# One tower layer with 64 experts: the last group's w2 in three loads per slot, the last rows' stores in five, and idle products around the last dispatch turns

**Trace summary.** The page is one execution under the profiler, slowest core; times in us unless marked ns, Lnnn a source line. Parts: engine busy times, 40 slices in busy tenths (PEclk is TensorE's granted clock), DMA queues, the critical chain, the costliest instruction groups (busy, mean ns, idle before and its releaser), DMA issues.

```text
span 294.5 us, 6342 instructions
## 1 busy us (share of the span) xinstructions
PE 241.9 (82%) x2577; PEld 152.0 (52%) x2577; DVE 167.6 (57%) x495; ACT 102.8 (35%) x255; POOL 62.7 (21%) x78
## 2 busy tenths in 40 slices
PE   1967889999999999998989959688774773789990
PEld 1945566687877878556245434344331331344450
DVE  6786969789897975863345644355440440535302
ACT  1014565757668585723223350020200200200211
POOL 4748785866404000000100000000000000000000
PEclk9999799999999999998699995899996897999997
DMA  4579287674970000099599999999999999999916
GB/s 82 163 174 340 41 297 207 244 253 139 342 300 3 3 1 2 2 382 414 174 350 381 424 423 408 421 419 411 417 422 413 417 420 411 416 422 398 383 39 214
DMA packets 22077, 82.26 MB, mean 279 GB/s; under 512 B 2560, under 2 KB 8416, under 8 KB 17952
## 3 DMA queue, kind: packets, MB, share of 16 engines
q1 hardware_dynamic: 18192, 78.37, 68.0%
q0 software_dynamic: 2208, 2.56, 4.3%
q10 hardware_dynamic: 1648, 0.94, 1.2%
HBM read 80.09 MB, written 1.77 MB: 278 GB/s over the span
## 4 chain that ended last, share of the span: by engine, by line
PE 44%; DMA 33%; DVE 12%; ACT 5%; issue 3%; SPq 1%; DVEq 0%; ACTq 0%
PE psum L493 38%; DMA ring<-in_L_ffn_w_dram 32%; PE psum L272 5%; DVE late L883 2%; DVE ring L878 2%; ACT ring L1304 2%; DVE hidden L1180 1%; DMA ring<-in_mask_BS_i_dram 1%; ACT late L1421 1%; ACT ring L1291 1%; DVE late L910 1%; DVE late L1085 1%; DVE hidden L963 1%; DVE late L956 1%; DVE hidden L888 1%
## 5 line engine op out<-in xcount | busy, mean ns | idle before, releaser
L493 PE MATMUL psum<-late 32*128 32x192 f32 (+5 forms) x608 | 60.7, 326 | 15.1 <-DVE hidden L1180 10.2
L493 PE MATMUL psum<-ring 128*32 128x128 f32 (+5 forms) x908 | 62.1, 322 | 5.7 <-ACT ring L1304 2.4
L493 PEld LDWEIGHTS psum<-late 32*128 32x128 f32 (+3 forms) x608 | 44.1, 188 | 33.6 <-DVE hidden L1180 12.8
L493 PEld LDWEIGHTS psum<-ring 128*32 128x32 f32 (+3 forms) x908 | 42.6, 147 | 18.5 <-issue 6.7
L493 PE MATMUL psum<-ring,group_slots 128*32 128x384 f32 x384 | 38.7, 559 | 11.7 <-DMA ring<-in_L_ffn_w_dram 11.0
L493 PE MATMUL psum<-ring,late 128*32 128x384 f32 (+2 forms) x428 | 45.4, 500 | 1.5 <-ACT late L1427 1.4
L1180 DVE TENSOR_TENSOR hidden<-hidden,psum 128x384 f32<-128x384 f32 x60 | 29.2, 550 | 26.4 <-PE psum L493 26.1
L1199 DVE COPY late<-psum 128x384 f32<-128x384 f32 x8 | 7.9, 983 | 48.6 <-PE psum L493 48.6
L878 DVE SCALAR_TENSOR_TENSOR ring<-ring,late 128x512 f32<-128x512 f32 x48 | 31.7, 701 | 6.8 <-ACT ring L1304 5.7
L487 POOL COPY group_slots<-slots_t 64x192 f32<-64x192 f32 (+1 forms) x16 | 5.5, 346 | 134.0 <-PE psum L493 87.2
L493 PEld LDWEIGHTS psum<-ring,group_slots 128*32 128x32 f32 x384 | 14.3, 124 | 35.1 <-issue 33.5
(11 more groups left out here) (121 smaller groups left out, 224.2 us busy)
## 6 DMA issues: line engine op xcount, KB each, us to landing
ring<-in_L_ffn_w_dram SPq DMA_DIRECT2D x58, 1152.0 KB, 10.8
ring<-in_L_ffn_w_dram SPq DMA_DIRECT2D x8, 576.0 KB, 6.0
late<-in_L_ffn_w_dram SPq DMA_DIRECT2D x2, 1152.0 KB, 9.0
out_dram<-hidden SPq DMA_DIRECT2D x4, 384.0 KB, 3.8
late<-in_L_tok_tok_table_dram,late POOLq DMA_INDIRECT x16, 3.4
ring<-in_L_tok_type_table_dram SPq DMA_DIRECT2D x1, 192.0 KB, 3.1
pos_type_table<-ring SPq DMA_DIRECT2D x1, 192.0 KB, 1.9
ring<-in_L_attn_Wq_dram SPq DMA_DIRECT2D x2, 96.0 KB
```

The source lines that it names most:

```text
L493: return pe.matmul(to, of, by, start=start, stop=stop, skip_group_check=True)
```

**Starting point.**

| | before |
|---|---|
| median of 3 runs | 297.69 us (294.92 to 298.63) |
| profiled execution, its own time | 296.2 us |
| its span in the profile | 294.5 us |
| PE busy | 241.9 us (82%) |
| DVE busy | 167.6 us (57%) |
| ACT busy | 102.8 us (35%) |
| DMA, mean over the span | 279 GB/s, 82.26 MB |
| chain that ended last | PE 44%, DMA 33%, DVE 12%, ACT 5% |

**Task.**

```
h = layernorm(tok_table[x] + pos_table[x] + type_table[types])       # 16 x 128 tokens, 192 wide
h = h + linear_attention(layernorm(h))                                # 12 heads
x = l2norm(layernorm(h));  logits = x @ l2norm(phi)                    # 64 experts, one slot each
d = softmax(logits over the 128 tokens);  c = softmax(logits over the experts)
xs = einsum('bmd,bmn->bnd', x, d)                                     # slots: dispatch
ys = gelu(einsum('bnd,ndh->bnh', xs, w1) + b1) @ w2 + b2              # w1: 64 x 192 x 768, w2: 64 x 768 x 192
out = h + einsum('bnd,bmn->bmd', ys, c)                               # combine
```

**Change tried.** The w2 of each slot of the last group comes in three loads, of three, two and one of its six rows, all slots' first parts ahead of their second and third; the products wait for each part where it is first used. The first store of the output, of two couples, is split in two, each behind its own ScalarE copy. Three idle products of 256 columns are put in: before the last but one dispatch turn, after it, and after the last one. The diff, whole:

```diff
--- before.py
+++ after.py
@@ -35,6 +35,8 @@
 FIRST = 3
 FILL = 3
 TINY = 1e-36
+
+PARTS = ((0, 3), (3, 5), (5, KT2))
 
 
 
@@ -229,7 +231,7 @@
         group_ready = sem("group_ready")
         vec_step = sem("vec_step")
         w1_loaded = [sem(f"w1_loaded{k}") for k in range(SLOTS)]
-        w2_loaded = [[sem(f"w2_loaded{half}_{k}") for k in range(SLOTS)] for half in range(2)]
+        w2_loaded = [[sem(f"w2_loaded{half}_{k}") for k in range(SLOTS)] for half in range(len(PARTS))]
         w1_used = sem("w1_used")
         w2_used = sem("w2_used")
         h_copied = sem("h_copied")
@@ -347,9 +349,9 @@
             def load_w2(slot, pair):
                 sp.dma_start(w2_slot(slot), w2_pairs[pair]).then_inc(w2_loaded[0][slot], 16)
 
-            def load_w2_half(slot, pair, half):
-                t = slice(half * (KT2 // 2), (half + 1) * (KT2 // 2))
-                sp.dma_start(w2_slot(slot)[:, :, t, :], w2_pairs[pair][:, :, t, :]).then_inc(w2_loaded[half][slot], 16)
+            def load_w2_part(slot, pair, part):
+                t = slice(*PARTS[part])
+                sp.dma_start(w2_slot(slot)[:, :, t, :], w2_pairs[pair][:, :, t, :]).then_inc(w2_loaded[part][slot], 16)
 
             for slot in range(EARLY_SLOT):
 
@@ -391,24 +393,28 @@
                             continue
                         load_w2(slot, i * SLOTS + slot)
                 else:
-                    for half in range(2):
+                    for part in range(len(PARTS)):
                         for slot in own:
-                            if half:
-                                sp.wait_ge(w2_loaded[0][slot], 16 * (i + 1))
+                            if part == 0:
+                                sp.wait_ge(w1_loaded[slot], 16 * (i + 1))
                             else:
-                                sp.wait_ge(w1_loaded[slot], 16 * (i + 1))
-                            load_w2_half(slot, i * SLOTS + slot, half)
-
-            for half in range(2):
-                for scalar in (True, False):
-                    c = couple(4 * half + (0 if scalar else 2))
-                    if scalar:
-                        sp.wait_ge(finished, 2 * (half + 1))
-                    else:
-                        sp.wait_ge(added, (NG - 1) * NC + 2 * (half + 1))
-                    sp.dma_start(out[J * c:J * (c + 2)].rearrange("b m d -> m b d"), hidden[:, J * c:J * (c + 2), :])\
-                        .then_inc(out_stored, 16)
-            sp.wait_ge(out_stored, 16 * 4)
+                                sp.wait_ge(w2_loaded[0][slot if part == 1 else SLOTS - 1], 16 * (i + 1))
+                            load_w2_part(slot, i * SLOTS + slot, part)
+
+            for n in range(2):
+                sp.wait_ge(finished, n + 1)
+                c = couple(n)
+                sp.dma_start(out[J * c:J * (c + 1)].rearrange("b m d -> m b d"), hidden[:, J * c:J * (c + 1), :])\
+                    .then_inc(out_stored, 16)
+            for half, scalar in ((0, False), (1, True), (1, False)):
+                c = couple(4 * half + (0 if scalar else 2))
+                if scalar:
+                    sp.wait_ge(finished, 2 * (half + 1))
+                else:
+                    sp.wait_ge(added, (NG - 1) * NC + 2 * (half + 1))
+                sp.dma_start(out[J * c:J * (c + 2)].rearrange("b m d -> m b d"), hidden[:, J * c:J * (c + 2), :])\
+                    .then_inc(out_stored, 16)
+            sp.wait_ge(out_stored, 16 * 5)
 
         @block.gpsimd
         def _(pool):
@@ -721,9 +727,12 @@
             turn_xn(LAST)
             keep_busy(3, 2 * P)
             logits(LAST)
+            keep_busy(0, 2 * P)
             turn_dispatch(LAST - 1)
+            keep_busy(0, 2 * P)
             slots(LAST - 1)
             turn_dispatch(LAST)
+            keep_busy(0, 2 * P)
             slots(LAST)
             keep_busy(0, 2 * P)
 
@@ -831,12 +840,13 @@
                     pe.wait_ge(y_ready, g)
                 add_b2(g)
                 for t in range(KT2):
-                    if t == KT2 // 2 and g == NG - 1:
+                    part = [p[0] for p in PARTS].index(t) if t in [p[0] for p in PARTS] else None
+                    if part == 1 and g == NG - 1:
                         rows_under(g, 4)
                         rows_under(g, 5)
-                    if t == 0 or t == KT2 // 2 and g == NG - 1:
+                    if part == 0 or part is not None and g == NG - 1:
                         for k in range(GP):
-                            pe.wait_ge(w2_loaded[0 if t == 0 else 1][GP * u + k], 16 * (i + 1) if t == 0 else 16)
+                            pe.wait_ge(w2_loaded[part][GP * u + k], 16 * (i + 1) if part == 0 else 16)
                     if t in (0, 4):
                         pe.wait_ge(act_ready, 2 * g + (1 if t == 0 else 2))
                     for k in range(GP):
```

**Effect.** Run time went down by 0.71%.

| | before | after |
|---|---|---|
| median of 20 runs | 297.62 us (294.92 to 299.08) | 294.92 us (293.71 to 296.64) |
| ratio | | 0.9929, 95% interval 0.9907 to 0.9951 |
| profiled execution, its span | 294.5 us | 292.3 us |
| PE busy | 241.9 us | 244.6 us |

The kernel became 0.7% faster, between 1.5 and 2.8 us by the interval. The executions also lie closer together: 2.9 us from the lowest to the highest, 4.2 us before. All ratios here leave out executions more than 1.5% above the fastest of their kernel and so flatter a kernel with many long ones; medians, means and ranges have them all.

A forecast was written before the change was run, and what follows sets the result against it. Bound around 140 us by work order: last slots, first group's w1 products, then the weight stream. 297.69 - 1.1 - 0.35 = 296.2 us, said as 296.4 because the clock may hold only in part; range 294.4 to 298.7 us.

The forecast's parts named there:

- The clock kept at 2.4 GHz frees the ring 2.1 us sooner: First expert group's 48 w1 products: 4.08 instead of 6.17 us, so ring and whole weight stream move 2.1 us sooner.
- The idle products delay the slots by 1.0 us: Router's last slots: three added products of 0.60 us each, partly hidden in TensorE's gaps, should delay them some 1.0 us.
- the 1.8 us: Before the last slots: the three idle products of 256 columns, 0.60 us each, of which some 1.0 us should delay.
- 1.1 us: Middle of the kernel: the gain if the clock holds; 1.0 us lost if it falls all the same.
- Loading w2 in three parts: 0.0 us: Last group's w2, 280 to 285 us: products did not wait for weights, so three parts move nothing on the path.
- Stores: 0.3 to 0.4 us: Tail: half the first store can start one ScalarE copy, 0.4 us, earlier; the end should follow by 0.3 to 0.4 us.
- The rival: Middle: clock falls as before and idle products add 1.0 us, giving 298.3 us; clock holding held a little likelier.

**Why the prediction was right, and what it sized wrongly.**

**The main cause.** The time fell from 297.62 to 294.92 us because the idle products keep TensorE at 2.4 GHz through the last slots and the first expert group. The three idle products alone gave a ratio of 0.9926 (0.9896 to 0.9956) to the kernel before, the change without them 0.9991 (0.9956 to 1.0026). The granted clock, as a mean over whole executions, was 0.931 in 23 of the kernel before, 0.935 in twelve of the change without them and 0.941 in twelve with them alone. The first group's 48 w1 products took 4.08 us with them, 6.17 us in the trace before, and they stand in front of a weight stream that keeps the DMA engines full until 280 us, so the end moves with them: from the first refill of the ring to the last group's w1 products it was 123.85 us before and 123.83 us after, though the clock fell in this stretch too, for 20 us before and 24 us after. In six other traces this stretch took 123.1 to 126.6 us, so that the two lie so close is in part chance.

**"The clock kept at 2.4 GHz frees the ring 2.1 us sooner."** Right in the two traces: 6.17 to 4.08 us. As an average it is a high figure. How long the clock stays low differs: with the idle products left out of the change it fell too, but was back within 3.4 us; the 48 products took 4.62 us, and the stretch from the last logits to the first refill was 1.0 us longer than after the whole change, not 2.6 us.

**"The idle products delay the slots by 1.0 us."** This term was mis-sized. From the last logits to the last slots it was 3.71 us after and 3.45 us before: 0.26 us. The prediction took 0.35 us out of each of two gaps and charged most of the rest of the 1.8 us; but the second and third products lie wholly in waits for ScalarE's copy of a turned matrix, and it is this chain, not TensorE, that sets when the slots begin. Only the first, ahead of the turn, delayed anything: the turn began 1.21 us after the last logits, 0.91 us before. The third product cost nothing: with it alone, the last slots began 3.46 us after the last logits.

**Left out: what else runs at the low clock.** The last slots went from 1.50 to 1.24 us, and the idle product already there, 1.22 us before and in front of the first group, to 0.70 us. With the 2.1 us and less the 0.26 us this makes, to 0.02 us, the 2.63 us by which the stretch from the last logits to the first refill shrank (12.28 to 9.65 us), where the prediction had 1.1 us.

**"Loading w2 in three parts: 0.0 us."** Nearly so. That the products "did not wait for their weights" was read from the window of 280 to 285 us, in which the DMA engines were busy for 0.11 of the time and TensorE for 4.89 us. That they finished early in the window doesn't say when the last load was reported as landed. With w2 in halves the second half waited 0.37 us in one trace and 0.73 us in another, both with the clock kept; in the trace before and after the start of that half moved from 1.66 to 1.48 us behind the row products, 0.18 us. In one trace with three parts the last part was waited for 1.44 us. In the times nothing of it can be told: the idle products alone 0.9926, the whole change 0.9929. Whether the three parts save a wait on average isn't shown.

**"Stores: 0.3 to 0.4 us."** Right: from the first ScalarE copy to the end of the span 7.64 us before, 7.26 us after. On its own it is too small for the times to show.

**The sum.** 296.4 us was forecast, within 294.4 to 298.7 us, and 294.92 us was measured: a forecast gain of 1.3 us, a measured one of 2.1 us by the ratio and 2.7 us by the medians. The direction and the mechanism held; the size was too small, and the range covered it because it was as wide as the spread of three runs. In the two profiled executions the terms add up: the stretch 2.63 us shorter, less 0.99 us by which its start came later, 0.2 us for w2 and 0.38 us for the stores make the 2.2 us between the spans (294.5 and 292.3 us). The rival, the clock falling all the same, did not come about in the trace after.

**Which idle product does it.** The third is enough, in the 0.35 us wait for the turned matrix before the last slots. Alone in the kernel before it gave 293.77 us, ratio 0.9900 (0.9853 to 0.9947), all runs within 2.1 us. The first two alone gave 294.99 us, ratio 0.9944 (0.9906 to 0.9983), with runs from 294.0 to 300.4 us (the mean of all twelve 296.37 us, against 297.11 us for the kernel before beside them): a part of the gain. The Trainium skill, page "TensorE: Matmul & The Clock Gate", section "A second HAM failure mode: psum-queue depth-cycling", tells of another kernel, in bf16, in which TensorE's micro-idles between groups of matmuls are frequent enough that the clock goes back and forth between its two levels. By that rule, the traces agree in part: in four traces the clock fell behind the 0.35 us wait before the last slots, within 0.3 us of it in the two without idle products and 1.3 and 1.5 us later in the two with the first two alone; in the four where a product filled this wait it held, though two of these kept the same wait before the slots ahead of them. Whether the third alone is really better than all three isn't settled; the intervals overlap.

**What stays open.** Why the first two products alone give a part of the gain; and how often the clock falls ahead of the first group in executions without a trace. Their mean granted clock is known, but not where it was low, and the traces have it low for 24 to 41 us in other places.

**What to carry to other kernels.**

Look at the clock by the microsecond ahead of the stage that opens a bandwidth-bound stream: a loss there moves the whole stream, while inside it the chain of waits can run through the DMA and not through TensorE, as from 145 to 262 us here. An idle product costs nothing if it lies in a wait that another engine's chain sets, so price it by when the next real product can start and not by its own length. Where a kernel's runs spread by 4 us, ask whether a clock that falls in some of them is part of the reason, compare the mean clock of long and short ones, and judge by medians of many runs.

**What the runs showed of the hardware.**

- In the kernel before, with TensorE busy for 0.65 to 1.00 of each microsecond from 133 us on (0.65 in those from 135 and 137 us), the granted clock went from 1.00 to 0.50 at about 137.8 us and was back at 144.7 us, with TensorE busy all that time. The page "TensorE: Matmul & The Clock Gate" of the Trainium skill, section "What's actually happening", names these two levels, 1.2 and 2.4 GHz; the traces agree (0.50 and 1.00). The windows:

```profile
core 0: us, PE busy (x), PEclk, DMA share, GB/s
...
137.00:138.00 1.00, 0.65 (x11) 0.92 1.01 404
138.00:139.00 1.00, 1.00 (x22) 0.50 0.97 401
...
144.00:145.00 1.00, 1.00 (x12) 0.66 0.12 46
```

- The low stretch behind the last slots lasted 6.8 us in this trace and 3.4 us in that of the change without idle products, from almost the same moment (137.8 and 138.0 us) and after the same instructions; it lasted 3.4 us too in the two traces with the first two idle products alone. In all eight traces the clock was low again in the expert groups, from some moment between 171 and 175 us and again from one between 239 and 247 us, for 3.4 to 10.2 us each time.
- Code that no kernel here changes ended at different times: the last logits began between 133.95 and 136.84 us in eight traces. That is as much as the change moves. From 10 to 70 us the granted clock was 0.97 in the three traces with the earliest start (to 134.36 us) and 0.91 to 0.94 in the five others (from 135.08 us).
- The seventh group's 48 w1 products, which follow a wait for weights of 3.8 us after the change and 5.7 us before, took from 5.58 to 6.91 us in the eight traces, against 4.08 us in the eighth group. The change leaves these slower products as they were.
- In the changed kernel without the third idle product one load of the last w2 part finished late: TensorE waited 1.44 us for it, until 284.01 us, while the DMA engines were busy for 0.29, 0.08 and 0.03 of the three microseconds from 281 us.
